# Attention maxima turned into rows on VectorE instead of TensorE, a reordered front, and one more up-projection inside the score loop

## The chip, the cores and the metric

One Trainium2 chip with 8 cores. Each core computes four of the 32 batches and holds all the weights; the cores exchange nothing. The metric is the device time in microseconds of the slowest core.

## The reference

```python
x = x + tanh(g_xattn[0]) * xattn(layernorm(x), ctx, ctx)   # x (32,56,128), ctx (32,1500,96)
x = x + tanh(g_ffn[0]) * moe(layernorm(x))                 # 8 experts, 128 -> 512 -> 128, top 2
# xattn: q = query@Wq+bq, k = key@Wk+bk, v = value@Wv+bv; 16 heads of 8
attn = softmax(einsum('bhqd,bhkd->bhqk', q, k) * 8**-0.5)
out = einsum('bhqk,bhkd->bhqd', attn, v) ... @ Wo + bo
# moe: gates = softmax(x@Wg+bg), kept for the top 2 and normalised
h = gelu(einsum('btd,edh->bteh', x, W1) + b1);  eo = h @ W2 + b2;  sum of gate * eo
```

## The kernel before

**Tiling.** A core has four batches of 56 tokens: 224 tokens in two tiles of 112, tile 0 being batches 0 and 1. The 1500 context rows of a batch are 12 tiles of 125, worked on in three groups g of four. Of a batch, 16 heads by 56 queries make 896 columns, which are seven blocks m of 128; blocks 0 to 3 hold the first half of the heads (n = 0), blocks 4 to 6 the second (n = 1).

**Stages of a batch.** The key product (`key`, line 1044, and for batches 2 and 3 the three matmuls of lines 1050 to 1053) gives the keys of a group. ScalarE (or GpSimd from batch 2 on) rounds them to `key_h`, ScalarE copies them whole to `key_full`, and GpSimd takes the difference `key_l` (line 550). A first pass of scores (`max`, line 1073) puts queries on partitions: VectorE reduces each result of 500 columns to one maximum (line 788). When a half's last group is reduced, `negate_max` (line 801) writes the negated maxima into column 0 of the zeroed `neg_max`. The job `row` turns them from a column over 128 partitions into a row: a matmul of each block with the identity on TensorE (line 1084) into a bank of PSUM, and one copy of one partition into row 96 of `q_quad`, on VectorE for batch 0 (`place_row`, line 808), on ScalarE after that (line 657). In the second pass (line 1130) that row is multiplied by a row of ones in `keys`, so that the scores of a unit arrive with the maximum taken off, and ScalarE takes their exponential (line 731). The `value` job (line 1095) makes the values of a group; `weigh` (line 1145) multiplies the probabilities of six units with them.

**Units and steps.** A unit is (batch, half n, tile t): 24 in a batch, 96 in all, in that order. Unit 12 is the first of half 1 of batch 0, unit 24 the first of batch 1. Units 0 to 11 need key copies by group of four tiles, unit 12 the whole second half.

**Order.** It is written by hand. Every engine goes through the same lists: `FRONT`, and then for each unit the letters of its step in `WORK`, where each letter takes the next job of its kind: m max, r row, k key, v value, w weigh, c rounding of the context (ScalarE), h up-projection of the first tile (line 1217), and a, d, p, y, t, l, g, s, b the steps of the first tile's attention output, second layer norm and gates. An engine skips the jobs it has no part in. GpSimd and SyncE have lists of their own. SyncE's queue holds, after the loads of the front, the key copies: three for each group of four heads (`copy_key_rows`, line 435), from `key_h`, `key_l` and `key_h`. Batch 0 has 18 of 62.5 KB, six for each group of tiles, and then six of 187.5 KB for half 1; the other batches have twelve of 187.5 KB, which are issued when `key_l` of the batch's third group is ready. Between them stand the loads of the fourth context and of W1 and W2. ScalarE's queue loads the third context (line 722) behind the copy of the values (0, 2).

**PSUM.** Three banks `scores_ps` for units, three `max_ps` for maxima (in the front, pairs of blocks take two banks), `pv_ps` and `misc_ps`. `FRONT_BANKS` says where a job of the front works.

**Front.** LayerNorm of the two tiles: statistics and the final scaling (line 778) on VectorE, the root on GpSimd (line 490). Six warm-up products, then the transposition of the normalised tile (line 1245), the queries (line 1251), and `FRONT`.

**Tail.** After the 96 units: the last six units' values, transposition of the sums (line 1157), the eighth up-projection, normalisation on VectorE, transposition of the heads (line 1164), the copy of `headsT` (line 837), the output projection (line 1170), the first tile's down-projections (`second`, line 1233), and the whole of the second tile's layer norm, gates and experts.

## Time and profile before

| | |
|---|---|
| median of 3 runs | 134.16 us (133.77 to 134.72) |
| the profiled execution | 134.24 us |
| its span, slowest core (core 3) | 132.4 us |
| spans of the 8 cores | 131.5 to 132.4 us |
| TensorE, matmul busy | 126.3 us (95%) |
| VectorE busy | 85.0 us (64%) |
| ScalarE busy | 84.6 us (64%) |
| GpSimd busy | 54.0 us (41%) |
| mean granted clock, all cores | 0.999 to 1.000 |
| DMA engines, queue of the SyncE and ScalarE loads | 50.8% of 16 engines' span |

The profile is of one execution, on its slowest core. A time in it counts from that core's first instruction; its span leaves out what lies around the program, so that the run's own time is 1.8 us longer. PE is TensorE, PEld its weight load, DVE VectorE, ACT ScalarE, POOL GpSimd, SPq and ACTq the queues on which SyncE and ScalarE issue DMAs. Busy shares are means over stages with different limits.

### The profile page before, as it was taken

Reading aid. Unit: us, or ns where it says so; the run is one execution under the profiler, and the core shown is the slowest. Engines: PE = TensorE matmul, PEld = TensorE weight load, DVE = VectorE, ACT = ScalarE, POOL = GpSimd, SP = SyncE. Lnnn points to the kernel's source line nnn. Section 1 sums busy time; section 2 is a strip of 40 time slices with the busy share of each in tenths; the row PEclk is TensorE's granted clock in tenths of the full one; section 3 lists DMA queues with packets and bytes.
Section 4 is the critical chain, followed back from the end, with each engine's and each line's share of the span. In section 5 each row is a group of like instructions: output and inputs, shape, how many; then the busy total and the mean of one; then the engine's idle time right before and its main releaser. Section 6 shows DMA issues by size and latency. Waiting matters only on the chain.

```text
span 132.4 us, 3822 instructions; the slowest of 8 cores (131.5 to 132.4 us)
## 1 busy us (share of the span) xinstructions
PE 126.3 (95%) x1508; PEld 110.9 (84%) x1508; DVE 85.0 (64%) x186; ACT 84.6 (64%) x178; POOL 54.0 (41%) x70
## 2 busy tenths in 40 slices
PE   6789999999999999999999999999999899999992
PEld 5547959778888898888888899889999799999992
DVE  5738967888785786857545864769532556666432
ACT  3339669767976689976848858975675780347300
POOL 7348686089898754986490010040000001400000
PEclk9999999999999999999999999999999999999999
DMA  3993459699998279979969988940000000000000
GB/s 85 175 241 74 98 109 255 140 199 234 210 221 188 90 150 199 234 165 242 267 169 207 225 192 194 264 181 5 0 0 5 0 0 5 0 2 17 5 0 17
DMA packets 5632, 16.77 MB, mean 127 GB/s; under 512 B 1327, under 2 KB 2956, under 8 KB 5614
## 3 DMA queue, kind: packets, MB, share of 16 engines
q1 hardware_dynamic: 5214, 15.68, 50.8%
q10 hardware_dynamic: 400, 0.85, 2.4%
q8 instruction: 12, 0.20, 0.6%
q14 instruction: 6, 0.05, 0.1%
HBM read 7.15 MB, written 0.11 MB: 55 GB/s over the span
## 4 chain that ended last, share of the span: by engine, by line
PE 89%; DMA 3%; POOL 3%; DVE 2%; ACT 1%; issue 1%; POOLq 0%
PE work_ps L1130 17%; PE work_ps L1073 15%; PE pv_ps L1145 14%; PE work_ps L1217 11%; PE work_ps L1233 11%; PE misc_ps L1095 7%; DMA x_nat<-x_dram 3%; PE misc_ps L1084 2%; PE pv_ps L1044 2%; PE work_ps L1044 1%; PE misc_ps L1050 1%; PE misc_ps L1053 1%; PE misc_ps L1051 1%; POOL key_l L550 1%; PE misc_ps L1157 1%; DVE xn L778 1%
## 5 line engine op out<-in xcount | busy, mean ns | idle before, releaser
L788 DVE TENSOR_REDUCE part_max<-work_ps 128x1 f32<-128x500 f32 (+1 forms) x78 | 52.4, 713 | 20.6 <-PE work_ps L1073 20.3
L731 ACT ACTIVATE prob_all<-work_ps 125x448 f32<-125x448 f32 x96 | 47.0, 545 | 12.9 <-PE work_ps L1130 12.3
L1130 PE MATMUL work_ps<-q_quad,keys 97*125 97x224 f32 x192 | 34.8, 284 | 0.1
L1130 PEld LDWEIGHTS work_ps<-q_quad,keys 97*125 97x125 f32 x192 | 29.8, 188 | 5.6 <-issue 2.5
L1073 PE MATMUL work_ps<-key_h,q_h 128*128 128x500 f32 x84 | 30.7, 410 | 0.6 <-POOL q_h L499 0.6
L1145 PE MATMUL pv_ps<-prob_all,val_gelu 125*17 125x112 f32 x768 | 21.5, 260 | 0.0
L1145 PEld LDWEIGHTS pv_ps<-prob_all,val_gelu 125*17 125x17 f32 x768 | 17.5, 97 | 2.5 <-ACT prob_all L731 1.1
L550 POOL TENSOR_TENSOR key_l<-key_full,key_h 128x500 fp32r<-128x500 f32 x12 | 15.0, 1256 | 6.6 <-ACT key_full L644 6.0
L1073 PEld LDWEIGHTS work_ps<-key_h,q_h 128*128 128x128 f32 x84 | 14.3, 191 | 2.9 <-issue 1.4
L1217 PE MATMUL work_ps<-x2T,w 128*128 128x112 f32 x128 | 16.4, 275 | 0.0
L1217 PEld LDWEIGHTS work_ps<-x2T,w 128*128 128x128 f32 x128 | 15.3, 192 | 0.2 <-issue 0.2
L490 POOL TENSOR_TENSOR rstd<-var_eps,minus_half 112x1 f32<-112x1 f32 x4 | 2.2, 550 | 31.2 <-DVE var_eps L773 31.2
L1095 PEld LDWEIGHTS misc_ps<-query_w,ctx_gelu 97*125 97x125 f32 x88 | 11.2, 187 | 0.5
L1095 PE MATMUL misc_ps<-query_w,ctx_gelu 97*125 97x128 f32 x88 | 11.6, 272 | 0.0
L925 DVE TENSOR_TENSOR ctx_gelu<-work_ps,later 128x448 f32<-128x448 f32 x8 | 5.0, 623 | 6.9 <-PE work_ps L1217 6.9
L917 DVE SCALAR_TENSOR_TENSOR x_out<-work_ps,gates_all,x_out 112x128 f32<-112x128 f32 x16 | 5.6, 349 | 5.9 <-PE work_ps L1233 5.8
L671 ACT ACTIVATE val_gelu<-misc_ps 125x512 f32<-125x512 f32 x11 | 6.6, 600 | 4.3 <-PE misc_ps L1095 4.0
L560 POOL TENSOR_TENSOR ctx_l<-ctx_gelu,ctx_h 97x500 fp32r<-97x500 f32 x6 | 7.5, 1259 | 3.7 <-ACT ctx_h L666 3.7
L513 POOL TENSOR_TENSOR q_quad<-q_mix,query_w 96x224 fp32r<-96x224 f32 x16 | 8.5, 559 | 1.1 <-ACT q_mix L716 1.1
L523 POOL TENSOR_TENSOR lexp<-euler,logit 112x8 f32<-112x8 f32 x2 | 3.3, 1650 | 12.2 <-DVE logit L867 12.2
L1233 PE MATMUL work_ps<-w,ctx_gelu 128*112 128x128 f32 x64 | 8.0, 274 | 0.1
L538 POOL TENSOR_TENSOR key_h<-key_full,zero 128x500 fp32r<-128x500 f32 x6 | 6.1, 1018 | 3.9 <-ACT key_full L644 3.9
(123 smaller groups left out, 146.4 us busy)
## 6 DMA issues: line engine op xcount, KB each, us to landing
keys<-key_h SPq DMA_DIRECT2D x28, 187.5 KB, 4.0
w<-W_dram SPq DMA_DIRECT2D x8, 512.0 KB, 8.3
keys<-key_l SPq DMA_DIRECT2D x14, 187.5 KB, 4.0
ctx_gelu<-ctxT_dram SPq DMA_DIRECT2D x2, 562.5 KB, 7.2
keys<-key_h SPq DMA_DIRECT2D x12, 62.5 KB, 2.4
ctx_gelu<-ctxT_dram SPq DMA_DIRECT2D x3, 187.5 KB, 5.6
ctx_gelu<-ctxT_dram ACTq DMA_DIRECT2D x1, 562.5 KB, 5.3
keys<-key_l SPq DMA_DIRECT2D x6, 62.5 KB, 2.5
```

The lines of the kernel that those rows point to most:

```text
L513: last = nc.gpsimd.tensor_tensor(out=q_quad[b % 2][0:3 * QR, g].rearrange("p (h q) -> p h q", q=NQ), in0=q_mix[:, g:g + 1, tokens].to_broa ...
L550: nc.gpsimd.tensor_tensor(out=key_l[b % 2][:, tiles].rearrange("c t p -> c (t p)"), in0=key_full[:, i % NG], in1=key_h[b % 2][:, tiles].re ...
L560: nc.gpsimd.tensor_tensor(out=ctx_l[:, i % 2], in0=ctxT[b % 2][:, GT * g:GT * g + GT].rearrange("c t p -> c (t p)"), in1=ctx_h[:, i % 2].b ...
L671: nc.scalar.activation(val[b % 2][:, GT * g:GT * g + GT, :, 0:2 * HD], bank_of(("value", b, g))[0:KP].rearrange("k (t p d) -> k t p d", t= ...
L731: nc.scalar.activation(prob_of(u), scores_ps[0:KP, u % SB, 0:HALF], ACT.Exp, scale=SCALE).then_inc(exp_done, 1)
L788: nc.vector.reduce_max(part_max[:, m0:m1, g], max_banks(b, i), AX_X).then_inc(max_reduced, 1)
L1073: last = mm(banks[:, m - m0], q_h[b % 2][:].rearrange("p h q -> p (h q)")[:, m * P:(m + 1) * P], key_h[b % 2][:, GT * g:GT * g + GT], star ...
L1095: last = mm(bank[0:KP, t * D:(t + 1) * D], ctxT[b % 2][:, GT * g + t], wv_rows, start=True, stop=True)
L1130: last = mm(scores_ps[0:KP, u % SB, (g % 2) * QN:(g % 2 + 1) * QN], keys[0:KS, b % 2, g, t], q_quad[b % 2][0:KS, g], start=True, stop=True)
L1145: last = mm(pv_ps[VW * j:VW * j + VC, r * PQ:(r + 1) * PQ], val[b % 2][:, t, J * r + j, :], prob_of(u)[:, j * PQ:(j + 1) * PQ], start=(t = ...
L1217: last = mm(bank[:, sl * TP:(sl + 1) * TP], w1[:, e, sl * P:(sl + 1) * P], x2T[:, t * TP:(t + 1) * TP], start=True, stop=True)
L1233: last = mm(second_bank(k), gelu[t][:, e, sl * TP:(sl + 1) * TP], w2[:, e, sl * D:(sl + 1) * D], start=(sl == 0), stop=(sl == SL - 1))
```

## The change

**Rows.** `neg_max` and a new `max_rows` have 32 columns a block. Behind each `negate_max` VectorE transposes the half in blocks of 32x32 into `max_rows`; the maxima then lie on partitions 0, 32, 64 and 96. Four copies of one partition (128 or 96 elements) take the place of the one copy from PSUM, on VectorE for batch 0 and on ScalarE for the others. TensorE's `row_job`, its bank and the rounded identity go.

**Front.** GpSimd's second root waits for the first scaling, and the ones of the values are set later. The first key product is split in two halves around the first transposition, a warm-up product there goes, the others have 192 columns for 208, `value (0,0)` stands ahead of the first maxima, and the other jobs are in another order and in other banks. The query weights are loaded in two parts, `wv` by itself. `q_quad_ready` counts halves. GpSimd spreads the second half of the heads of batch 1 before the third `key_l` of batch 1.

**Lists.** `WORK` is new throughout, among it key (1,2), which moves from step 6 to step 11 of batch 0. `EARLY` is 8: all up-projections of the first tile are in batch 3, and in the tail the first down-projection stands where the eighth was.

```diff
-    EARLY = 7
+    EARLY = 8
...
-    FRONT = [("max", 0, 0), ("query", 1), ("max", 0, 1), ("key", 0, 2), ("max", 0, 2), ("value", 0, 0),
-             ("max", 0, 3), ("select",), ("max", 0, 4), ("value", 0, 1), ("max", 0, 5), ("value", 0, 2),
+    FRONT = [("value", 0, 0), ("max", 0, 0), ("key", 0, 1), ("max", 0, 1), ("query", 1), ("max", 0, 2), ("key", 0, 2),
+             ("max", 0, 3), ("value", 0, 1), ("max", 0, 4), ("select",), ("max", 0, 5), ("value", 0, 2),
              ("key", 1, 0), ("row", 0, 0), ("key", 1, 1)]
     KEYS_BY_ACT = 2
-    FRONT_BANKS = {("key", 0, 0): "pv", ("key", 0, 1): "second", ("key", 0, 2): "pv", ("value", 0, 1): "pv",
-                   ("key", 1, 0): "first", ("key", 1, 1): "pv"}
-    WARM, WARM_COLS = 6, 208
+    FRONT_BANKS = {("key", 0, 0): "pv", ("value", 0, 0): "second", ("key", 0, 1): "pv", ("key", 0, 2): "second",
+                   ("value", 0, 1): "pv", ("key", 1, 0): "first", ("key", 1, 1): "pv"}
+    WARM, WARM_COLS = 6, 192
...
     WORK = [
-        ("m", "mv", "mm", "mvm", "", "m", "mk", "mmm", "wr", "cm", "", "mmv", "m", "cm", "mckm", "m", "wmm",
-         "k", "m", "mm", "wr", "mm", "m", "k"),
-        ("", "mm", "mwm", "", "mvmm", "", "", "mv", "mc", "c", "mmwrm", "mm", "", "kmc", "", "m", "wm", "m",
-         "km", "mm", "", "rmw", "", "k"),
-        ("m", "mm", "vmw", "mv", "m", "mm", "r", "wa", "m", "", "d", "mm", "pm", "wm", "", "v", "mm", "", "v",
-         "", "wy", "rm", "", "m"),
-        ("tm", "ml", "", "w", "mm", "", "m", "mw", "g", "gg", "hr", "h", "g", "w", "g", "h", "", "h", "", "h",
-         "", "s", "whb", "h")]
+        ("m", "", "mm", "vm", "m", "", "m", "m", "m", "mw", "mm", "rmkwcm", "m", "", "m", "mcvm", "m", "m",
+         "v", "mmm", "cr", "k", "mmw", "mm"),
+        ("mk", "m", "w", "m", "mk", "", "mrmm", "vmc", "mwm", "", "mcmv", "m", "mm", "ck", "m", "w", "mmm",
+         "", "k", "m", "rm", "mwm", "m", "m"),
+        ("vmm", "", "mkm", "w", "m", "", "am", "wr", "d", "mm", "m", "v", "m", "m", "pw", "m", "", "m", "m",
+         "m", "rw", "", "m", "v"),
+        ("m", "m", "v", "wy", "m", "m", "tm", "w", "lhr", "", "", "hg", "h", "h", "gg", "g", "w", "h", "gh",
+         "hs", "", "", "wb", "h")]
...
-        neg_max = sb("neg_max", [P, MT, P], F32R)
-        ident_r = sb("ident_r", [P, P], F32R)
...
+        neg_max = sb("neg_max", [P, MT, RB])
+        max_rows = sb("max_rows", [P, MT, RB])
...
+        def row_block(n, k):
+
+            return max_rows[RB * k:RB * k + 1, slice(*((0, MH), (MH, MT))[n])]
+
+        def row_place(b, n, k):
+
+            return q_quad[b % 2][SR:KS].rearrange("p g n -> p (g n)").rearrange("p (m k c) -> p m k c", k=P // RB, c=RB)[
+                :, slice(*((0, MH), (MH, MT))[n]), k]
...
+                    if g % 2:
+                        half.then_inc(q_quad_ready, 1)
...
-            for t in range(TILES):
-                root(0, t)
+            root(0, 0)
+            pool.wait_ge(ln_done[0], 1)
+            root(0, 1)
             pool.wait_ge(query_w_loaded, 16)
-            value_ones(0)
-            value_ones(1)
...
+            value_ones(0)
+            value_ones(1)
             spread_quads(0)
             spread_heads(1, 0)
-            for g in range(NG):
+            for g in range(2):
                 split_low(1, g)
+            spread_heads(1, 1)
+            split_low(1, 2)
...
-            spread_heads(1, 1)
...
-            act.dma_start(query_w[:], query_in).then_inc(query_w_loaded, 16)
+            first, end = QUERY_AT["wv"]
+            act.dma_start(query_w[:, 0:first], query_in[:, 0:first]).then_inc(query_w_loaded, 16)
+            act.dma_start(query_w[:, first:end], query_in[:, first:end]).then_inc(wv_loaded, 16)
...
             def row_job(b, n):
 
-                first, end = ((0, MH), (MH, MT))[n]
                 act.wait_ge(max_transposed, 2 * b + n + 1)
                 if b >= 2:
                     act.wait_ge(scored, units_of(b - 2))
-                nc.scalar.activation(q_quad[b % 2][SR:KS].rearrange("p g n -> p (g n)")[:, first * P:end * P],
-                                     misc_ps[0:KS - SR, 0:(end - first) * P], ACT.Copy).then_inc(rows_placed, 1)
+                for k in range(P // RB):
+                    last = nc.scalar.activation(row_place(b, n, k), row_block(n, k), ACT.Copy)
+                last.then_inc(rows_placed, 1)
...
-            nc.scalar.activation(ident_r[:], ident, ACT.Copy).then_inc(ident_ready, 1)
             copy_xnT(0)
             key_job(0, 0)
-            key_job(0, 1)
-            act.wait_ge(q_projected, 2)
-            nc.scalar.activation(q_full[:, TP:TOK], query_bank(1), ACT.Identity, bias=bq_c
-                                 ).then_inc(q_copied[1], 1)
-            for t in range(TILES):
-                act.wait_ge(q_copied[t], 1)
-            nc.scalar.activation(q_round[:], q_full[:], ACT.Copy).then_inc(q_rounded, 1)
             for job in FRONT:
+                if job == ("query", 1):
+                    act.wait_ge(q_projected, 2)
+                    nc.scalar.activation(q_full[:, TP:TOK], query_bank(1), ACT.Identity, bias=bq_c
+                                         ).then_inc(q_copied[1], 1)
+                    for t in range(TILES):
+                        act.wait_ge(q_copied[t], 1)
+                    nc.scalar.activation(q_round[:], q_full[:], ACT.Copy).then_inc(q_rounded, 1)
...
+                dve.wait_ge(neg_max_ready, 2 * b + n + 1)
+                if b >= 1:
+                    dve.wait_ge(rows_placed, 2 * b + n - 1)
+                nc.vector.transpose(max_rows[:, first:end].rearrange("p m c -> p (m c)"),
+                                    neg_max[:, first:end].rearrange("p m c -> p (m c)")).then_inc(max_transposed, 1)
 
             def place_row(n):
 
-                first, end = ((0, MH), (MH, MT))[n]
                 dve.wait_ge(max_transposed, n + 1)
-                nc.vector.tensor_copy(q_quad[0][SR:KS].rearrange("p g n -> p (g n)")[:, first * P:end * P],
-                                      misc_ps[0:KS - SR, 0:(end - first) * P]).then_inc(rows_placed, 1)
+                for k in range(P // RB):
+                    last = nc.vector.tensor_copy(row_place(0, n, k), row_block(n, k))
+                last.then_inc(rows_placed, 1)
...
-            for e in late[:-2]:
-                keep_hidden(0, e)
             finish_acc()
-            for e in late[-2:-1]:
-                keep_hidden(0, e)
             denominators(1)
             normalise(1)
-            keep_hidden(0, NE - 1)
...
+            def first_key_half(n):
+
+                half = slice(n * GT // 2, (n + 1) * GT // 2)
+                if n == 0:
+                    claim(("key", 0, 0))
+                    pe.wait_ge(ctx_part[0], 16)
+                    pe.wait_ge(ctx_ones_loaded, 32)
+                last = mm(bank_of(("key", 0, 0))[:, n * CK // 2:(n + 1) * CK // 2], wk_rows, ctxT[0][:, half],
+                          start=True, stop=True)
+                if n == 1:
+                    last.then_inc(k_projected, 1)
...
-            def row_job(b, n):
-                bank = claim(("row", b, n))
-                pe.wait_ge(neg_max_ready, 2 * b + n + 1)
-                if b == n == 0:
-                    pe.wait_ge(ident_ready, 1)
-                first, end = ((0, MH), (MH, MT))[n]
-                for m in range(first, end):
-                    last = mm(bank[:, (m - first) * P:(m - first + 1) * P], neg_max[:, m], ident_r[:],
-                              start=True, stop=True)
-                last.then_inc(max_transposed, 1)
...
+                    pe.wait_ge(wv_loaded, 16)
...
+                pe.wait_ge(*read_of(("key", 0, 2)))
...
-                    if n == 0:
-                        pe.wait_ge(q_quad_ready, b + 1)
+                    pe.wait_ge(q_quad_ready, 2 * b + n + 1)
...
+            first_key_half(0)
             transpose_x(0)
-            keep_warm()
+            first_key_half(1)
             project_queries(0)
-            key_job(0, 0)
             transpose_x(1)
-            key_job(0, 1)
...
-            for e in late[:-2]:
-                hidden(0, e)
             for v in range(len(units) - GROUP, len(units)):
                 value_unit(v)
-            for e in late[-2:-1]:
-                hidden(0, e)
             transpose_acc(1)
-            hidden(0, NE - 1)
+            second(0)
             transpose_heads(1)
-            second(0)
```

## Rows read from the trace of the kernel before

**Rows 1.** Chain of work that ended last: shares by line; then start, us, what.

```profile
by line: PE work_ps L1130 16.5%; PE work_ps L1073 15.0%; PE pv_ps L1145 14.5%; PE work_ps L1217 10.9%; PE work_ps L1233 10.8%; PE misc_ps L1095 7.4%; DMA x_nat<-x_dram 2.8%; PE misc_ps L1084 2.2%; PE pv_ps L1044 2.0%; PE work_ps L1044 1.3%;
...
24.92 0.85 PE misc_ps L1044 x2
...
30.83 0.88 PE misc_ps L1095 x8
...
31.71 0.46 PE work_ps L1130 x2
...
32.17 0.23 PE work_ps L1073
...
39.08 1.27 PE pv_ps L1145 x48
...
40.35 0.59 PE misc_ps L1084 x4
...
43.03 0.43 PE work_ps L1130 x4
...
103.33 0.88 PE work_ps L1217 x8
```

**Rows 2.** Busy time by stretch: each engine, granted clock, DMA share, GB/s.

```profile
26.00:32.00 6.00, 5.44 (x75) 4.55 (x75) 5.24 (x9) 3.91 (x9) 4.92 (x7) 1.00 1.02 219
...
40.00:60.00 20.00, 20.00 (x263) 17.20 (x252) 14.11 (x25) 16.24 (x34) 14.79 (x17) 1.00 0.76 170
```

**Rows 3.** Timeline: DMA issues of key copies and third context, unit 12.

```profile
11.69 0.58 SPq L435 DMA_DIRECT2D keys<-key_h  x1
...
17.39 0.36 ACTq L722 DMA_DIRECT2D ctx_gelu<-ctxT_dram  x1
...
31.69 0.29 PEld L1130 LDWEIGHTS work_ps<-q_quad,keys 97*125 97x125 f32 x2 [0.17 <-DMA keys<-key_h]
...
32.85 1.88 SPq L435 DMA_DIRECT2D keys<-key_h  x2
```

**Rows 4.** Landing: third context (L722), then key copies issued at 31.9, 32.9.

```profile
DMA to landing us min/median/max: 5.3/5.3/5.3
...
DMA to landing us min/median/max: 4.0/4.6/5.3
```

**Rows 5.** The same timeline, around the first score unit.

```profile
17.75 0.17 DVE L801 TENSOR_REDUCE neg_max<-part_max 128x4 fp32r<-128x12 f32 x1
...
18.73 0.68 DVE L808 CAST q_quad<-misc_ps 1x512 fp32r<-1x512 f32 x1 [0.82 <-PE misc_ps L1084]
...
19.53 0.29 PEld L1130 LDWEIGHTS work_ps<-q_quad,keys 97*125 97x125 f32 x2 [0.76 <-issue]
```

**Rows 6.** Timeline of the front: start, us, engine, line, what, idle before.

```profile
5.20 0.29 ACT L702 ACTIVATE ident_r<-key_w 128x128 fp32r<-128x128 f32 x1
...
5.34 1.09 POOL L490 TENSOR_TENSOR rstd<-var_eps,minus_half 112x1 f32<-112x1 f32 x2 [2.37 <-DVE var_eps L773]
...
5.93 1.03 DVE L778 TENSOR_SCALAR xn<-x_nat,mean_var,rstd 112x128 f32<-112x128 f32 x2
...
10.50 5.88 DVE L788 TENSOR_REDUCE part_max<-work_ps 128x2 f32<-128x1000 f32 x5 [1.31 <-PE work_ps L1073]
```

**Rows 7.** Timeline: GpSimd and VectorE around 27 to 30 us.

```profile
27.00 1.26 POOL L550 TENSOR_TENSOR key_l<-key_full,key_h 128x500 fp32r<-128x500 f32 x1 [4.91 <-ACT key_full L644]
...
29.11 0.94 POOL L499 TENSOR_TENSOR q_h<-q_full,query_w 128x448 fp32r<-128x448 f32 x1
...
29.24 0.90 DVE L933 TENSOR_SCALAR bo_gated<-later,gate_tanh 112x128 f32<-112x128 f32 x1
```

**Rows 8.** Timeline of the tail, from the last value units on.

```profile
107.39 0.14 PEld L1164 LDWEIGHTS misc_ps<-key_w,heads 112*128 112x128 f32 x1
...
108.11 0.26 DVE L837 COPY headsT<-misc_ps 128x112 f32<-128x112 f32 x1
...
108.42 0.47 PE L1170 MATMUL misc_ps<-later,headsT 128*112 128x128 f32 x2
```

23 lines of the change are left out of this document (7 added, 16 removed).

## The prediction

> **What bounds the kernel now.** I read the chain of work that ended last first. By its shares TensorE lines make up nearly all of it [rows 1], and in the middle of the kernel TensorE is busy in all of 20.00 us [rows 2]. A matmul taken out of the score loop is therefore worth its whole slot, unless something else becomes late. Then I looked for the stretches where something else does set the pace. Between 26 and 32 us TensorE is busy for 5.44 of 6.00 us, and there the DMA engines are full, with a share of 1.02 [rows 2]. The timeline shows why: unit 12 (batch 0, first tile of the second half) starts at 31.69 straight behind a wait for a key copy [rows 3]. The first of the 24 copies of batch 0 is issued at 11.69, so the last of them lands 20.0 us later. The 562 KB load of the third context, issued at 17.39 on ScalarE's queue, takes 5.3 us [rows 3, 4] and sits in front of copies 10 to 12. So there are three regions: the front (up to 19.53), batch 0 up to unit 24 (43.0), which key copies pace together with TensorE, and the rest, TensorE alone [rows 1, 5]. The granted clock is 1.00 in both stretches read, which is the 2.4 GHz level [rows 2].
>
> The sum is made against the profiled execution, 134.24 us with a span of 132.4 us; the median of the runs is 134.16, so it stands for them. A difference of about 1% is what a measurement of this kernel tells from none.
>
> **The rows (maxima as a row of q_quad).** Line L1084 goes from TensorE. It has 2.2% of the 132.4 us chain, 2.9 us, for eight jobs; the one shown with four matmuls has 0.59 [rows 1]. I count 0.5 for the first job (front), 0.6 for the one before unit 24, and 1.8 for those behind unit 24. What comes in their place is a VectorE transposition of 128 elements a partition, not in this trace. Below, the small reduction that precedes it takes 0.17 [rows 5]; above, a cast of 512 from PSUM takes 0.68 [rows 5]; a reduction of 1000 elements takes 1.18 (5.88 for five) [rows 6], so a fixed part near 0.1 and 1.1 ns an element give about 0.25, which I take. Eight of them lie on an engine that has room. Behind it stand four copies of one partition instead of one: on ScalarE a 128-column copy from SBUF takes 0.29 [rows 6]; four are between 0.3 (if they overlap almost wholly) and 1.2, and I take 0.9, against 0.6 for one, six times. ScalarE's queue behind them holds the exponentials; three score buffers and the other jobs of the step (0.23 a maximum, 0.88 a value job, 1.27 a group of value units [rows 1]) cover 0.3 more, so I cost it at nothing; without that cover it is 6 × 0.3 = 1.8 us.
>
> The Trainium skill speaks against this edit (VectorE: DVE Perf Modes, Rules for kernel authors): it sends a 128×128 transpose to TensorE where PSUM will do, and names VectorE only for 32×32 blocks. Only the first column of each block is wanted here, and its 311 ns for 128×128 bf16 on VectorE, used as an estimate, would move the sum by less than 0.1 us.
>
> **The front.** VectorE's first normalisation starts at 5.93 and the second ends at 6.96, while GpSimd's two roots run from 5.34 to 6.43 and the ones for the values behind them [rows 6]. An operation of that size should take 0.3; most of the excess is in the first. With the second root held back behind the first normalisation and the ones moved, xn of tile 0 is ready near 6.3 rather than 6.9. In between TensorE does the first half of the first key product (0.43), whose context is there by then. The transposition and the query product come 0.6 earlier; the second key half takes the place of one warm-up matmul of like length. key_h is then ready near 7.8, and the first pair of maxima waits only for q_h, near 8.6. The first reduction starts near 9.4 instead of 10.50 [rows 6]. Six reductions at 1.2 with small gaps bring neg_max to 16.6 instead of 17.75 [rows 5, 6]. Then, instead of 1.7 us through TensorE and a cast (17.75 to 19.42), 0.25 for the transposition and about 0.9 for four copies: rows at 17.9. TensorE, with all its jobs, is through at about 17.7, and the copy of key (1,0) out of its bank ends near 18.1. Unit 0 starts at 18.2 instead of 19.53, a lead of 1.3. Splitting the query load puts one more issue on ScalarE's queue, before it has anything else to do; the value weights are wanted at 7.5. I cost it at nothing, at 0.4 (one issue) if that is wrong.
>
> **Batch 0 up to unit 12.** The lead does not arrive as such. SyncE's copies start when key_l(0,0) is done, which follows q_full on GpSimd: 1.0 earlier, 10.7. The load of the third context is issued behind value job (0,2), near 16.3 instead of 17.39, and lands 5.3 later, 21.6 [rows 3, 4]; the copies for units 4 to 7 follow it by 0.8, so 22.4. The new list has only four maxima and one value job in the steps of units 0 to 3, 4 × 0.22 + 4 × 0.23 + 0.88 = 2.7 [rows 1], so unit 4 is wanted at 20.9 and waits 1.5. Units 4 to 7 hold 1.6 of work and ScalarE needs 1.9 for their exponentials: unit 8 near 24.4. Steps 8 to 11 hold 4 × 0.22 + 6 × 0.23 + 2 × 1.27 + 0.85 = 5.65 and 0.2 of changeovers: unit 12 at 30.3. Its copies, which landed at 31.7, land 1.0 earlier, at 30.7. Unit 12 starts at 30.7, 1.0 ahead.
>
> **Units 12 to 24.** Before: 12 × 0.22, 13 × 0.23, three keys of 0.69, two groups of 1.27 are 10.2, with the row 10.8, and the chain has 11.3 (31.71 to 43.03) [rows 1], so 0.5 of changeovers. After: 13 maxima, two value jobs, one key, one group, 9.35; with 0.5 it is 9.85, unit 24 at 40.5. The key product (1,2), however, moves from step 6 to step 11, near 28.0. From its start at 24.92 [rows 1] to the end of key_l at 28.26 [rows 7] it takes 3.3, and the copies of batch 1 can start at 31.3 instead of 28.3. The sixth of them, issued at 32.85, lands 5.3 later [rows 3, 4], 38.1, or 9.8 after the first; with an empty queue ahead somewhat less, 9.0 to 9.8. They land at 40.3 to 41.1, when unit 24 is ready. I take 40.8 for unit 24 against 43.0: a lead of 2.2. The second half of q_h for batch 1 (0.94 at 29.11 [rows 7]), for which TensorE waited ahead of unit 12, now comes ahead of key_l(1,2), and that wait is out of the sum of steps 8 to 11 above.
>
> **Unit 24 to the last value unit.** The list has moved work behind this point: two keys of 0.69, one maximum of 0.23 and the eighth up-projection of 0.88 [rows 1], 2.5 in all, less the 1.8 of the rows. So 0.7 of the lead is given back: 1.5 left. The copies of batches 2 and 3 also start some 2 us later against their units; before, TensorE waits for none of them, and I cost this at nothing, at up to 1 if their cover is thinner than 2.
>
> **The tail.** The eighth up-projection has left the gap between the head sums and their transposition; the first down-projection takes its place, and nothing is left to cover the copy of headsT. Before, the project matmul starts at 108.42, 1.03 after the transposition at 107.39, held by the 0.88 of the down-projection. After, it waits for the transposition's end and a copy of 0.26 that no keep_hidden delays: 0.65 after it [rows 8]. Gain 0.35.
>
> Sum: 134.24 − 2.2 + 0.7 − 0.35 = 132.4, 1.3% less.
>
> **Rivals.** *The copies of batch 0 do not move* (20%). If the DMA engines, full from 26 to 32, are what spaces them and not their start, unit 12 stays at 31.7 and unit 24 comes at 41.5. The share of 1.02 speaks for it; that copies 1 to 9 are far apart, one each 0.62, speaks against it. 134.24 − 1.5 + 0.7 − 0.35 = 133.1.
>
> *The ports between VectorE and GpSimd* (12%). The scaling of bo took 0.90, from 29.24 to 30.14, and ended just after GpSimd's 0.94 from 29.11 [rows 7]; so did the first normalisation [rows 6]. The four new copies from SBUF to SBUF for row (0,0) run while GpSimd spreads the quads. If each waits for one GpSimd operation (0.5 to 0.94), the row is placed 2 us later, unit 0 starts at 20.0, unit 4 at 22.7 instead of 22.4, and little of it gets past the copies: 132.4 + 0.4 = 132.8. The Trainium skill (SBUF — State Buffer, Who interferes with whom) calls this an exclusive lock on a shared port pair, held for the whole instruction, which the 0.90 agrees with; if it holds for these copies, this rival is what happens.
>
> *Copies no longer in the way* (8%). If they land as early as TensorE wants them, unit 24 comes at 18.2 + 9.9 + 9.35 + 0.9 = 38.4, and the end 2.4 earlier: 130.0.
>
> *The late key (1,2) costs more than the rest brings* (15%; the other side). One mechanism: ScalarE, with exponentials and copies ahead, and GpSimd pass it on late, and the copies of batch 1 start after 31.3. Every later microsecond is one at the end. From unit 24 at 42.6 on (copies starting at 33.1) the kernel is no faster; at 44.0 it is over 1% slower, 135.6, for which I give 5%. The three-step path has 3.3 now [rows 1, 7] and would need 5.1; against it speaks that its engines have little else there.
>
> **Chances.** The forecast has 45%, with its own range 131.5 to 133.0. Faster by over 1% (under 132.8): nearly all of it, the 8%, half of the port case and a quarter of the first rival, 0.62. Slower by over 1%: 0.05. Within 1%: 0.33. The range that leaves two in ten out is 131.0 to 134.0; it holds the bounds of the row copies' 0.3 and 1.2 as far as they reach the path.
>
> **What would show it.** Right: no L1084; the first reduction near 9.4; unit 0 near 18.2 and a wait for a key copy at unit 4; unit 12 at 30.7, unit 24 near 40.8; 0.5 us of idle TensorE between the last head transposition and the project matmul; clock still 1.00. Wrong: row copies of over 0.4 each, or behind GpSimd; TensorE waiting for ScalarE after step 20 of a batch; copies of batch 1 starting after 32.

## The result and the profile after

The changed kernel takes 139.19 us (median), the one before 133.97 on the same chip: a ratio of 1.0375, with a 95% interval of 1.0315 to 1.0434. It was forecast at 132.4. The profiled execution took 139.32 us and its slowest core, core 7, 137.3. Over all cores of the compared runs the median span is 135.2 us; of the kernel before it is 131.7. An execution in which the cores of one die run at a lower granted clock takes some per cent longer (one of the four of the changed kernel, 155.03 us); such ones, and those over 1.5% above the fastest of their kernel, are left out of every ratio, and the traces of e5_keys_behind, e7_tensor_rows and e10_pool_gaps are of executions that were left out.

Of the profile's page, matmul busy and granted clock in 40 slices of 3.4 us (9 is 90% or more):

```profile
PE   6799991499999999999999999999999979999993
...
PEclk9999999559999999999999999999999999999999
```

There is one hole in TensorE's work, in slices 7 and 8, and behind it the clock falls. Busy time by stretch (columns as in [rows 2]), core 7:

```profile
20.00:26.00 6.00, 1.23 (x3) 0.19 (x1) 5.81 (x6) 2.21 (x5) 5.60 (x7) 0.79 0.91 201
26.00:32.00 6.00, 5.94 (x29) 5.54 (x30) 2.96 (x5) 3.40 (x8) 0.00 (x0) 0.65 0.80 165
40.00:60.00 20.00, 20.00 (x251) 17.36 (x251) 15.64 (x29) 18.18 (x41) 17.96 (x22) 1.00 0.72 166
```

From 20 to 26 us TensorE works for 1.23 of 6.00 us, while VectorE (5.81) and GpSimd (5.60) are nearly full. From 26 to 32 it is full, but at a mean granted clock of 0.65: for 6.83 us the records have it at 0.5, the 1.2 GHz level, on every core. The 40 to 60 stretch is as before. The first stretch in the kernel before (core 3):

```profile
20.00:26.00 6.00, 6.00 (x42) 5.22 (x41) 4.97 (x8) 5.19 (x13) 1.95 (x2) 1.00 0.77 195
```

What TensorE waited for, in total, times, longest:

```profile
PE work_ps L1140 <- DVE q_quad L825: 4.8, 1, 4.8
...
PE pv_ps L1072 <- DMA ctx_gelu<-ctxT_dram: 0.9, 1, 0.9
...
PE misc_ps L1180 <- DVE headsT L854: 0.4, 1, 0.4
```

L1140 is the first score unit, L825 the row copy of `place_row`. The row's instructions and GpSimd's beside them, from the timeline of core 7:

```profile
20.14 0.31 DVE L818 STREAM_TRANSPOSE max_rows<-neg_max 128x128 f32<-128x128 f32 x1
20.49 5.42 DVE L825 CAST q_quad<-max_rows 1x128 fp32r<-1x128 f32 x4
...
19.30 2.12 POOL L521 TENSOR_TENSOR q_quad<-q_mix,query_w 96x224 fp32r<-96x224 f32 x4 [0.80 <-ACT q_mix L728]
21.38 0.94 POOL L507 TENSOR_TENSOR q_h<-q_full,query_w 128x448 fp32r<-128x448 f32 x1
22.28 2.43 POOL L559 TENSOR_TENSOR key_l<-key_full,key_h 128x500 fp32r<-128x500 f32 x2
24.66 0.93 POOL L507 TENSOR_TENSOR q_h<-q_full,query_w 128x448 fp32r<-128x448 f32 x1
...
21.52 4.16 DVE q_quad L825
```

The transposition takes 0.31. The four copies take 0.49, 0.51, 4.16 and 0.22: the third (the last line, a piece of the chain) starts 0.14 after GpSimd's spreading of the heads (L507) and ends 0.08 after the last of four GpSimd operations that follow each other without a gap. It has this length on every core. So the row is placed at 25.9, and unit 0 starts at 26.06; on core 5, whose front is 3 us earlier, at 22.89 instead of the 18.65 to 19.56 of the cores before.

A second thing shows on cores 1 and 7, which end 2 to 3 us behind the rest (136.9 and 137.3 for 133.9 to 134.8). The front of core 3, then of core 7 (TensorE):

```profile
5.87 0.77 PE L1072 MATMUL pv_ps<-ctx_gelu,key_w 97*128 97x250 f32 x2 [0.35 <-DMA ctx_gelu<-ctxT_dram]
6.47 0.26 PE L1255 MATMUL misc_ps<-key_w,xn 112*128 112x112 f32 x1
...
7.50 1.05 PE L1106 MATMUL work_ps<-query_w,ctx_gelu 97*125 97x128 f32 x8
...
3.71 1.81 PE L1249 MATMUL work_ps<-prob_all 128*128 128x192 f32 x5
6.38 1.17 PE L1072 MATMUL pv_ps<-ctx_gelu,key_w 97*128 97x250 f32 x2 [0.86 <-DMA ctx_gelu<-ctxT_dram]
7.35 0.39 PE L1255 MATMUL misc_ps<-key_w,xn 112*128 112x112 f32 x1
...
8.98 1.93 PE L1106 MATMUL work_ps<-query_w,ctx_gelu 97*125 97x128 f32 x8
...
11.55 1.82 PE L1054 MATMUL pv_ps<-ctx_gelu,key_w 97*128 97x500 f32 x2
```

The first key half (L1072) waits for the context and holds the transposition (L1255) behind it. On core 7 TensorE stands from the end of the warm-up products (3.71 + 1.81 = 5.52) to 6.38, and then eight value products take 1.93 us instead of 1.05: half the pace, until about 10.6 on core 1 and 13.2 on core 7, where two key products still take 1.82 (L1054; 1.00 on core 3). It must be the 1.2 GHz level. The column of the granted clock reads 1.00 there only because the trace of core 7 has no record of the clock before 13.19 (core 1: 10.57; the other cores: 4.5 to 7.5). Core 7 of e1_act_rows, further down, has the same slow products, and a record. Both from 8.2 to 11.6 us, the changed kernel first:

```profile
8.20:11.60 3.40, 3.40 (x15) 3.21 (x15) 0.96 (x2) 1.93 (x4) 2.08 (x2) 1.00 0.43 128
8.20:11.60 3.40, 3.40 (x15) 3.23 (x15) 0.96 (x2) 1.93 (x4) 2.22 (x2) 0.50 0.53 142
```

### The profile page after: what moved, and what is told of

It reads as the page before. It is cut to its first block, busy times and chain, and to the rows that moved or that the text cites. A ratio compares the mean times of both kernels' runs of the same rounds, so it can differ in the third digit from the quotient of the medians.

```text
span 137.3 us, 3797 instructions; the slowest of 8 cores (133.9 to 137.3 us)
## 1 busy us (share of the span) xinstructions
PE 127.0 (92%) x1480; PEld 112.1 (82%) x1480; DVE 91.6 (67%) x200; ACT 88.6 (65%) x195; POOL 53.1 (39%) x70
## 4 chain that ended last, share of the span: by engine, by line
PE 88%; DVE 6%; DMA 3%; SPq 1%; issue 1%
PE work_ps L1140 18%; PE work_ps L1095 16%; PE pv_ps L1155 15%; PE work_ps L1227 10%; PE work_ps L1243 10%; PE misc_ps L1106 6%; DVE q_quad L825 4%; DMA ctx_gelu<-ctxT_dram 3%; PE pv_ps L1072 1%; PE work_ps L1106 1%; PE pv_ps L1054 1%; PE misc_ps L1060 1%; PE misc_ps L1063 1%; PE misc_ps L1061 1%; DVE part_max L800 1%; PE misc_ps L1167 1%
## 5 line engine op out<-in xcount | busy, mean ns | idle before, releaser
L1140 PE MATMUL work_ps<-q_quad,keys 97*125 97x224 f32 x192 | 36.8, 289 | 4.8 <-DVE q_quad L825 4.8
L1140 PEld LDWEIGHTS work_ps<-q_quad,keys 97*125 97x125 f32 x192 | 31.7, 193 | 10.8 <-issue 7.4
L1095 PE MATMUL work_ps<-key_h,q_h 128*128 128x500 f32 x84 | 33.2, 434 | 0.0
L1095 PEld LDWEIGHTS work_ps<-key_h,q_h 128*128 128x128 f32 x84 | 15.6, 201 | 2.4 <-issue 1.4
L1106 PE MATMUL misc_ps<-query_w,ctx_gelu 97*125 97x128 f32 x80 | 11.0, 282 | 0.0
L1106 PEld LDWEIGHTS misc_ps<-query_w,ctx_gelu 97*125 97x125 f32 x80 | 10.4, 198 | 0.2
L507 POOL TENSOR_TENSOR q_h<-q_full,query_w 128x448 fp32r<-128x448 f32 x7 | 6.9, 995 | 3.1 <-DVE q_full L990 3.1
L1243 PEld LDWEIGHTS work_ps<-w,ctx_gelu 128*112 128x112 f32 x64 | 7.3, 177 | 0.2 <-issue 0.2
```

The costliest lines, as they stand in the source:

```text
L507: nc.gpsimd.tensor_tensor(out=q_h[b % 2][:, heads8, :], in0=q_full[:, tokens].rearrange("p (a q) -> p a q", a=1).to_broadcast([P, HEADS // ...
L1095: last = mm(banks[:, m - m0], q_h[b % 2][:].rearrange("p h q -> p (h q)")[:, m * P:(m + 1) * P], key_h[b % 2][:, GT * g:GT * g + GT], star ...
L1106: last = mm(bank[0:KP, t * D:(t + 1) * D], ctxT[b % 2][:, GT * g + t], wv_rows, start=True, stop=True)
L1140: last = mm(scores_ps[0:KP, u % SB, (g % 2) * QN:(g % 2 + 1) * QN], keys[0:KS, b % 2, g, t], q_quad[b % 2][0:KS, g], start=True, stop=True)
L1243: last = mm(second_bank(k), gelu[t][:, e, sl * TP:(sl + 1) * TP], w2[:, e, sl * D:(sl + 1) * D], start=(sl == 0), stop=(sl == SL - 1))
```

## The experiments

Three causes are to be told apart: VectorE's copies held by GpSimd's operations (the theory), copies of one partition that are slow by themselves, and the new front and lists. The runs e2_pool_hold and e1_act_rows repair the row in two ways.

### Who holds the copy

**e2_pool_hold.** GpSimd does not start its run of four before the row is placed.

```diff
             spread_quads(0)
+            pool.wait_ge(rows_placed, 1)
             spread_heads(1, 0)
```

> The changed kernel, VectorE still copies, but GpSimd waits for the row of batch 0, half 0, before it spreads the heads of batch 1, so that no GpSimd operation follows the quads until the row is placed. Theory (starvation by GpSimd): the third copy takes 0.25 us instead of 4.16, unit 0 comes about 4 us earlier; GpSimd's later work (key_l of batch 1) starts some 1 us earlier than it would behind a 5.4 us wait but up to 1 us later than in the run with ScalarE's copies; time within 0.5 us of that run, near 134.7. Rival (VectorE's copies are slow by themselves): the third copy still takes over 2 us, and the time is above 139.2, since GpSimd now stands too.

132.58 us, 0.988 of before (0.983 to 0.994): 6.6 us better than the changed kernel for one wait, and 2 us better than the 134.7 expected. Timeline of core 1:

```profile
18.79 1.48 DVE L826 CAST q_quad<-max_rows 1x128 fp32r<-1x128 f32 x4
...
20.35 0.94 POOL L507 TENSOR_TENSOR q_h<-q_full,query_w 128x448 fp32r<-128x448 f32 x1 [0.63 <-DVE q_quad L826]
```

The third and fourth copy now take 0.22 each, and the clock stays at 1.00 on all cores. Only GpSimd's start was changed, so it was GpSimd that held VectorE.

**e12_hold_later** and **e13_hold_two** have the same wait one and two operations later.

> As e2_pool_hold, but GpSimd waits for the first row one operation later, behind the spreading of the heads of batch 1 (0.94 us). Theory (the copy that has not begun when GpSimd starts is held until GpSimd's run of operations ends, here a run of one): the third copy takes 1.0 to 1.2 us for 0.25, unit 0 comes 0.7 to 0.9 later than in e2_pool_hold (18.4 on its fast cores), 19.2, and the time is 132.6 to 133.6. Rival (it was a rule per operation, each copy waits for one): with one operation the third copy takes about 1.0, and the fourth is free, so this run is the same; it then differs only in that four operations in the changed kernel should have cost one each to the copies, which they did not.

> As e12_hold_later, but GpSimd waits for the first row behind two operations (heads of batch 1, 0.94 us, and one key_l, 1.24 us), which are issued into each other with no gap. Theory (the copy gets its turn only when GpSimd's run ends): the third copy takes 0.88 + 1.23 = 2.1 us and the fourth 0.25, TensorE waits 2.6 to 3.0 us ahead of unit 0, unit 0 - first transposition = 14.4 us (12.55 with GpSimd waiting at once, 13.2 with a run of one, 17.0 in the changed kernel). Rival (it gets in after the first operation here, and only more than two or the last spreading blocks it): third copy 0.9.

The third copy takes 0.88 us behind one operation and 2.08 behind two, on all eight cores. e13_hold_two, timeline of core 6:

```profile
17.47 3.34 DVE L826 CAST q_quad<-max_rows 1x128 fp32r<-1x128 f32 x4
...
18.36 0.94 POOL L507 TENSOR_TENSOR q_h<-q_full,query_w 128x448 fp32r<-128x448 f32 x1
19.26 1.23 POOL L559 TENSOR_TENSOR key_l<-key_full,key_h 128x500 fp32r<-128x500 f32 x1
```

Behind runs of 0, 1, 2 and 4 operations the copy takes 0.22, 0.88, 2.08 and 4.16: behind a run it ends each time 0.07 to 0.09 after the run's end. The times were 133.14 (0.991 of before, 0.986 to 0.996) and 135.23 in a single run.

**e10_pool_gaps** keeps the order of the changed kernel and lets GpSimd wait, after each of the four, for its own end.

```diff
             spread_heads(1, 0)
+            pool.wait_ge(q_h_ready, 2)
             for g in range(2):
                 split_low(1, g)
+                pool.wait_ge(k_l_ready, NG + g + 1)
             spread_heads(1, 1)
+            pool.wait_ge(q_h_ready, 3)
             split_low(1, 2)
```

> The changed kernel (VectorE copies, GpSimd does not wait for the row), but behind each of GpSimd's four operations that follow the quads GpSimd waits for that operation's own end, so that they are no longer issued into each other; between two of them a gap of some 0.1 to 0.2 us is left. Theory A (VectorE's copy gets its turn only when GpSimd has nothing running, and a short gap is enough): the third copy ends with the first of the four, about 1 us, unit 0 comes 3 us earlier than in the changed kernel, time 133.5 to 134.5. Theory B (in a gap of that size GpSimd still goes first): 4.2 us as before, time 139.

135.37 us, 1.005 (0.9995 to 1.011). A gap of 0.08 us is enough for the third copy (0.88); the fourth then meets the next `key_l` and takes 1.30. Theory A, but I had forgotten that the fourth copy pays as well, and so came out a microsecond too low; the clock also falls behind the wait on five of the eight cores of the trace.

**e1_act_rows.** ScalarE copies the rows of batch 0 too.

```diff
-                elif job[0] == "row" and job[1] >= 1:
+                elif job[0] == "row":
                     row_job(*job[1:])
...
-                elif job[0] == "row" and job[1] == 0:
-                    place_row(job[2])
```

> The changed kernel with one thing different: the row copies of batch 0 are made by ScalarE too, not by VectorE. Theory (VectorE's copies from SBUF to SBUF are starved by GpSimd's back-to-back operations, 4.16 us for the third of four): the four copies take 1.26 us, unit 0 comes about 4 us earlier on every core (near 18.9 on cores 3 and 5, near 22 on core 7), the granted clock does not fall behind it, and the time is 139.2 - 4.5 = 134.7, between 133.7 and 135.5. Rival (a copy of one partition into q_quad is slow whoever makes it, because the tile or its DMA neighbours are busy): ScalarE's copies take as long, time 139. Rival (the rows are not what costs, the front and the list are): the wait goes, the time stays above 137.

133.73 us, 0.998 (0.994 to 1.001). ScalarE's copies are not held; but they stand behind the two copies of key (1,0) in its queue (core 1):

```profile
17.20 0.58 ACT L657 ACTIVATE key_full<-work_ps 128x500 f32<-128x500 f32 x1
17.80 1.26 ACT L670 ACTIVATE q_quad<-max_rows 1x128 fp32r<-1x128 f32 x4
...
PE work_ps L1138 <- ACT q_quad L670: 1.7, 1, 1.7
```

TensorE still waits for 1.7, and the clock falls behind that wait on three of eight cores of the trace; on a fourth, core 7, the low level lies in the front (8.2 to 11.6).

### What the wait and the clock cost

**e3_filled_gap.** Thirteen idle products go into the gap ahead of unit 0.

```diff
+    FILLERS = 13
...
+            pe.wait_ge(max_reduced, FIRST_PAIRS)
+            for i in range(FILLERS):
+                keep_warm()
             for u, (b, t, n) in enumerate(units):
                 score_unit(u)
```

> The changed kernel with thirteen warm-up products (about 4.2 us on TensorE, results not used) put ahead of unit 0, where TensorE stands for 4.8 us while the row is copied. The row is as late as before. Theory (two costs: the wait of about 4.3 us, and the fall of the granted clock to 0.5 for 6.83 us behind it): the clock stays at 1.00, unit 0 stays where it is, unit 24 comes 1 to 2.5 us earlier, and the time falls to 137.0 - 138.2. Rival (the clock falls for another reason): it falls again and the time stays at 139. Rival (behind the wait the key copies of batch 1 pace, not TensorE): the clock stays up and the time moves by less than 0.5.

136.09 us, 1.014 (1.008 to 1.019), 0.9 below the window. Busy time by stretch, core 1; the copies still take 5.44:

```profile
20.00:26.00 6.00, 5.38 (x33) 4.92 (x32) 5.09 (x5) 1.89 (x5) 4.70 (x5) 1.00 0.79 192
26.00:32.00 6.00, 6.00 (x82) 5.24 (x81) 5.64 (x11) 4.82 (x12) 0.00 (x0) 1.00 0.80 161
```

The row is as late, the clock stays up behind it on all eight cores, and 3.1 us come back. By the median spans over all cores: changed kernel 135.2, gap filled 132.3, GpSimd held 129.6, so 2.9 for the fall of the clock and 2.7 for the wait. These medians also hold more or fewer cores with the slow front. Without them, from the first transposition to the end, the median core of the three traces has 127.9, 125.9 and 123.0: the fall of the clock costs 2.1 us and the wait 2.8.

### The rows, the lists and the late key

**e4_rows_alone.** The kernel before with only the rows changed.

> The kernel before with the rows alone changed (transposition on VectorE, four copies of one partition, VectorE for batch 0), the old front, lists and tail. Theory (starvation): the copies of the first row stand again next to GpSimd's work of batch 1, so unit 0 is 2 to 5 us late and the time is 136 to 139, against 134.0 before. Rival (only the new order on GpSimd, four operations back to back, makes the copies slow): copies of 0.3 to 0.5 us, unit 0 near 19, TensorE saves the 1.8 us of row matmuls behind unit 24, time 132 to 133.

135.92 us median, 1.006 of before (1.001 to 1.012) in the compared runs. The first row's copies take 1.29, since GpSimd happens to stand for 0.64 after one operation:

```profile
17.49 1.29 DVE L819 CAST q_quad<-max_rows 1x128 fp32r<-1x128 f32 x4
...
17.06 0.94 POOL L506 TENSOR_TENSOR q_h<-q_full,query_w 128x448 fp32r<-128x448 f32 x1
18.63 2.47 POOL L557 TENSOR_TENSOR key_l<-key_full,key_h 128x500 fp32r<-128x500 f32 x2 [0.64 <-ACT key_full L651]
...
PE work_ps L1130 <- ACT q_quad L664: 2.5, 3, 1.2
```

Both expectations missed. The copies are fine, yet the rows bring nothing: with the old lists TensorE waits on every core 2.5 us in three places for ScalarE's row copies. It seems that the matmuls that are gone were cover for them; that was not tried by itself.

**e7_tensor_rows.** The changed kernel with the rows of before (and two letters of a step swapped).

> The changed kernel with the rows as before: TensorE turns them by a matmul with the identity, one copy of one partition out of PSUM on VectorE for batch 0, on ScalarE after that; front, lists and tail as changed (two letters of one step are swapped, since the row's bank asks for it). Theory: the copy from PSUM is not starved (0.7 to 1.0 us), unit 0 comes near 19.5, no clock fall; TensorE pays eight row jobs again, 2.9 us in all, of which 2.4 behind unit 0. Against the run in which GpSimd waits (132.6) it is 1.5 to 2.5 slower, 134.1 to 135.1, so about the kernel before. Rival (the front and the lists lose by themselves): over 136.

141.43 us, 1.049 (1.040 to 1.059), 6 us over the window, where the rival (front and lists lose by themselves) had put it. Not the copy: unit 0 comes 12.14 us after the first transposition on core 3, 0.4 sooner than in e2_pool_hold, with GpSimd running. But TensorE's row job now waits for maxima, and others for its bank (core 3):

```profile
PE work_ps L1140 <- DMA keys<-key_h: 1.5, 1, 1.5
...
PE misc_ps L1043 <- DVE q_quad L814: 1.0, 1, 1.0
PE misc_ps L1095 <- DVE neg_max L807: 1.0, 1, 1.0
```

On this core the clock also falls behind the first of these waits (0.60 from 24 to 28 us); on core 1, where it does not, the waits between units 0 and 24 are 3.5 us in all. From unit 24 to unit 95 core 3 needs 63.25 us against 60.05. With e4_rows_alone this shows that rows and lists are one change: each without the other loses.

**e9_key_at_six.** In e2_pool_hold, key (1,2) goes back to step 6 (`"m"` becomes `"mk"`, `"rmkwcm"` becomes `"rmwcm"`).

> The kernel in which GpSimd waits for the first row (e2_pool_hold), with key (1,2) back at step 6 of batch 0, where the kernel before has it. Theory (the late key sets when the copies of batch 1 start, 30.8 to 32.4, but TensorE does not wait for them, since no wait for a copy shows ahead of unit 24): the copies of batch 1 start up to 3 us earlier, on queues that are full with those of batch 0; unit 12 comes 0 to 1 us later, since TensorE has 0.4 more to do before it and its copies may land later; unit 24 moves by less than 0.5 and the time stays within 132.3 and 133.2. Rival (the late key holds unit 24 up): unit 24 near 38.5 and time 131.0 to 132.0.

133.99 us, 0.996 (0.992 to 1.001). The copies of batch 1 start at 26.8 to 29.0 instead of 30.7 to 32.5, and unit 24 is not earlier for it: 33.95 us after the first transposition on core 0, against 33.56. So the late key holds nothing up. It does not help either: with key (1,2) at step 6 TensorE waits up to 0.9 for a copy at unit 12 and without it does not, but unit 12 comes as late. The time is over my window (132.3 to 133.2); three of the eight cores of the trace have the slow front of core 7, which may be why.

**e8_early_seven.** In e2_pool_hold, the eighth up-projection returns to the tail.

```diff
-    EARLY = 8
+    EARLY = 7
...
             transpose_acc(1)
+            hidden(0, NE - 1)
+            transpose_heads(1)
             second(0)
-            transpose_heads(1)
             project(1)
```

> The same kernel as e2_pool_hold with the eighth up-projection back in the tail, between the two transpositions, as in the kernel before, and the first down-projection behind it. Theory (the prediction's last term: what leaves the score loop, 0.88, comes back in the tail, less what it covers there, so that having it in the loop gains 0.35): the last unit comes 0.9 earlier, the tail is 1.2 longer, time 132.6 + 0.35 = 132.95, within 132.7 and 133.3. Rival (the gaps of the tail hold it for nothing): time 131.7 to 132.4.

132.84 us, 0.989 (0.984 to 0.994), no difference from e2_pool_hold in time. The median core is 0.5 faster (129.1), not slower: in the new list the eighth stands behind unit 95 as well, so nothing ahead of unit 95 changes. In the tail it stands between the two transpositions, the first down-projection comes behind the second transposition, and the 0.4 wait for `headsT` is gone (28.7 us from unit 95 to the end, against 29.3). So the place that the change gives the eighth up-projection loses half a microsecond.

### The front's slow cores

**e5_keys_behind** and **e6_warm_seven** change the start of e2_pool_hold's front: the key halves behind the query product; or seven warm-up products for six.

> The kernel of the run in which GpSimd waits for the first row (e2_pool_hold), with the front's start as in the kernel before: first transposition, one warm-up product, query product, and only then both halves of the first key product. Theory (the first key half, which waits for the context's transfer, stands ahead of the transposition, so a core whose context lands late starts late, and behind that idle time its TensorE runs at half pace for 2 to 4 us): the first transposition comes at 5.9 to 6.2 on all cores where x is in time, against 5.86 to 6.99 now, every core has the same matmul spacing, the spread of the cores' spans falls under 1.2 us (1.7 now), and the time falls from 132.6 to 131.8 - 132.3; the fast cores lose 0.3 to 0.6 because the first keys come later. Rival (the late cores are late because x or the weights land late): the spread stays, time 132.6 to 133.0.

> The same kernel (e2_pool_hold) with seven warm-up products for six: TensorE works until about 5.95 instead of 5.31, so the idle time ahead of a late context is 0.64 shorter. Theory (it is the idle time ahead of the first key half that leaves the next matmuls at half pace): the spacing of the key halves is 0.22 to 0.3 on nearly all cores, the slowest core gains about 1 us, the fast ones lose up to 0.5, and the time is 131.8 to 132.6. Rival (the late context alone counts, not the pace behind it): nothing gained on the slow cores, 0.5 lost on the fast, time 132.6 to 133.1.

133.63 us (0.994, 0.990 to 0.997) and 133.73 (0.996, 0.993 to 0.999): neither gains, and both expectations of the time missed. In both traces no core has the half-pace value job, as expected; unit 95 starts on the median core 0.5 and 0.3 later than in e2_pool_hold. What else they lose is at the very end: the last store of the output, issued at the same moment behind unit 95, lands 1.6 us later on every core of e2_pool_hold, but 2.7 to 3.4 later on three cores of e5 and five of e6. None of the other traces of these kernels shows it, and its cause stays open. So these two runs agree with the reading of the front and say nothing sure on its worth.

**e11_key_between** has the order transposition, key half, query, key half, transposition.

> The kernel of e2_pool_hold with the front's start in this order: first transposition, first half of the first key, query product, second half, second transposition. The first transposition waits for x alone, and the key half fills the 0.5 us in which ScalarE copies the transposed tile. Theory (the late cores of the changed kernel are those on which TensorE stood idle for the context and then worked at half pace): first transposition at 5.9 to 6.2 on all cores, first reduction 8.9 to 9.4 on the fast ones, at most 9.8 where the context is late (10.9 now), time 131.8 to 132.5. Rival (a late context holds the query product as it held the transposition): same spread as now, 132.6 to 133.

132.69 us, 0.990 (0.987 to 0.994), just over the window and no better than e2_pool_hold. The transposition comes at 5.95 on all cores, the first reduction at 9.0 on seven. Core 0 has it at 11.05, at half pace with hardly a wait for the context: TensorE stood only for the half microsecond between the warm-up products and 5.96. So the half pace does not need the key half ahead of the transposition.

**e14_best** adds e8's tail to it.

> e11_key_between (GpSimd waits for the first row; front starts transposition, key half, query, key half) with the eighth up-projection back between the two transpositions of the tail. Theory (the two changes are independent: the front start takes late cores away, and the up-projection fills a gap of 0.5 us in the tail in which TensorE waits for the sums): median core span 129.0, time 132.2, between 131.7 and 132.6, ratio to before 0.985. Rival (the up-projection in the tail costs what the loop saves): 132.7 to 133.0.

133.08 us median, over the window; in the compared runs 0.988 (0.983 to 0.994). The median core is at 129.05 as expected, but four of eight cores of the trace have the half pace, and the slowest core sets the time.

**e15_first_row_tensor.** In e14_best row (0,0) alone goes over TensorE and PSUM, and GpSimd doesn't wait.

```diff
...
+            def first_row():
+                bank = claim(("row", 0, 0))
+                pe.wait_ge(neg_max_ready, 1)
+                for m in range(MH):
+                    last = mm(bank[0:RB, m * P:(m + 1) * P], neg_max[:, m], ident, start=True, stop=True)
+                last.then_inc(max_transposed, 1)
...
```

> e14_best, but row (0,0) alone is turned by TensorE (four products with the identity, in float32) into a bank of PSUM and copied by one VectorE operation of 512 elements, and GpSimd does not wait for it. Theory (a copy out of PSUM is not held by GpSimd: 0.68 us in the run with all rows on TensorE): unit 0 comes 12.1 to 12.5 us after the first transposition (12.7 in e14_best), no clock fall, the row products (0.7 to 1.2 us) lie where TensorE waits anyway, and GpSimd's work of batch 1 comes 1 us earlier: time 131.5 to 132.4, up to 0.4 under e14_best. Rival (copies of batch 0 pace units 4 to 12 anyway): same time as e14_best within 0.3. Rival (the row products hold up key (1,0) or (1,1) in TensorE's queue): unit 0 later than in e14_best, time above 132.6.

132.44 us, 0.990 (0.987 to 0.994). The copy out of PSUM beside the first of GpSimd's four operations, core 2:

```profile
19.93 0.68 DVE L829 CAST q_quad<-misc_ps 1x512 fp32r<-1x512 f32 x1 [1.30 <-PE misc_ps L1112]
...
19.90 0.94 POOL L509 TENSOR_TENSOR q_h<-q_full,query_w 128x448 fp32r<-128x448 f32 x1
```

It takes the 0.68 of [rows 5]. It starts 0.03 behind GpSimd's operation, ends 0.23 before it, and isn't held. As a time it is the same as holding GpSimd: unit 0 comes 12.85 after the first transposition on core 0, not the 12.1 to 12.5 expected (12.73 on core 2 of e14_best).

**e16_row_warm_seven** is that with seven warm-up products.

> e15_first_row_tensor with seven warm-up products for six, so that TensorE works until 5.6 to 5.95 us, when the first transposition's input is ready, and no longer stands from 5.31 to 5.95. Theory (cores on which TensorE stood idle there are now and then left at half pace until about 10.5 us: two of eight in the trace of e15, four of eight in that of e14, none in e6 with seven products): no core with a half-pace value job (spacing 0.21 for 0.11 us), first reduction 8.9 to 9.3 on all cores, median core span 129.0, mean of the slowest core 130.0 for 130.7, time 131.6 to 132.2. Rival (the half pace comes at random, or from the wait for the context behind the transposition): the same share of late cores, time 132.3 to 132.8.

131.76 us, 0.984 (0.980 to 0.989): the best of all, within the window; its interval still overlaps that of e15_first_row_tensor. No core of its trace is at half pace; the median core is the same (129.1), and the slowest core's mean falls from 130.7 to 130.05. Front of its slowest core, 7:

```profile
3.72 2.19 PE L1265 MATMUL work_ps<-prob_all 128*128 128x192 f32 x7
...
7.80 1.05 PE L1122 MATMUL work_ps<-query_w,ctx_gelu 97*125 97x128 f32 x8
```

That it is the filled time and not chance is likely, not proven. The traces of the changed kernel and of its variants with six warm-up products have 13 times eight cores, of which 25 are at half pace. Of the 20 on which TensorE did not stand behind the warm-up products none is slow; of the 69 on which it stood for over 0.3 us, 24 are. With seven products (e6_warm_seven, e16_row_warm_seven) it is none of 16, on four of which it still stood for 0.38 to 0.63. But two of the 13 traces have no slow core, and neither has e5_keys_behind, where TensorE stands for 0.43 to 1.14 us on every core and a warm-up product follows the transposition.

## Why the prediction was wrong

**The step that failed** is the one on the first row: "rows at 17.9", from "about 0.9 for four copies". They took 5.42. The forecast had this as a rival, the ports between VectorE and GpSimd, at 12%. The trace had shown the case it needed: a 0.90 us scaling that ended just behind a 0.94 us GpSimd operation [rows 7]. What it says, VectorE's copies held by GpSimd's operations, is what happened, and its price was wrong in two terms.

- "Each waits for one GpSimd operation", 2 us in all. A copy that starts behind GpSimd's waits until GpSimd stands, 4.16 us for a run of four. I had left the order of GpSimd's list out: after the change the spreading and two `key_l` followed each other with their inputs long ready.
- "+0.4, little of it gets past the copies." With unit 0 at 20.0 that may hold; at 22.9 on core 5 it does not, and unit 4 came at 27.38 (22.4 in the forecast, 22.7 in the rival), in part because the clock is low there.

A third term was in no case: the clock. Behind TensorE's wait of 4.8 us it is low and costs 2.1 us more (2.9 by the median spans). With the wait this is 4.9 us (5.6). Against the median core of before (131.7) e2_pool_hold is at 129.6, so the rest of the change had brought 2.1.

**The rest of the working** can be read from e2_pool_hold, where the row is not held. Core 0 there and core 0 of the kernel before, whose x landed about equally early:

| | before | forecast, as a difference | e2_pool_hold |
|---|---|---|---|
| unit 0 | 18.65 | −1.3 | 18.41 (−0.24) |
| unit 12 | 30.97 | −1.0 | 29.81 (−1.16) |
| unit 24 | 42.15 | −2.2 | 39.42 (−2.73) |
| unit 95 | 101.91 | −1.5 | 99.47 (−2.44) |
| end of span | 131.54 | −1.85 | 128.77 (−2.77) |

- *Front.* The lead of 1.3 at unit 0 was read on core 3, where the first transposition was at 7.04; on most of the others it was at 5.95 to 6.19, in the kernel before too. Most of the lead was that one core's late x. With 5.95 as the base, "0.6 earlier" for the transposition is 0.1. From there core 0 has its first reduction 0.5 sooner (2.99 us for 3.47), as meant, but from the reduction to unit 0 it needs 9.56 for 9.09: even when not held the four copies take 1.48, not 0.9, and the first two (0.49 and 0.51) run beside GpSimd's quads. That the first key half needs the context and now stands ahead of the transposition was missed; it puts the transposition at 7.35 on core 7. So was the half pace, which is on one core in four and makes the way from the transposition to unit 0 up to 2.3 us longer (18.71 on core 7, 16.44 on core 3); e11_key_between and e14_best have it without that order. Against a slowest core of 132.4 before, e2_pool_hold's slowest averages 130.65, so of 2.1 us on the median core 1.75 reach the time.
- *Batch 0.* Unit 12 was forecast at 30.7 and came at 29.8. It was to wait for its key copies; it does not, and the copies hold units 4 and 8 instead (0.27 each on core 0, up to 0.9 on others; the forecast had 1.5 at unit 4). Units 12 to 24 took 9.61 for 9.85. The key (1,2), weighed as the slower rival at 15%, did no harm (e9_key_at_six).
- *Behind unit 24.* "0.7 given back" was 0.3 (60.05 against 59.76). The parts are right: between these units stand two keys, one maximum and one up-projection more (seven for six; the eighth of the new list and the seventh of the old stand behind unit 95), and the 17 matmuls of the rows are gone. TensorE is full in both. What the sum lacked is that the maxima go by faster: from one to the next matmul it is 0.248 us for 0.264 (core 0), 0.7 over 46 of them, of which the other jobs give 0.3 back.
- *The four ScalarE copies*, "at nothing", were hidden in the new lists, 1.26 us a row for the 0.9 taken. In the old lists TensorE waits 2.5 for them (e4_rows_alone; the forecast's price without cover was 1.8): the cover lies in where the list puts the row.
- *Tail*: gain 0.35 forecast, 29.63 to 29.30 measured, 0.33. But an up-projection of 0.88 has left this stretch, so 0.55 of it came back, 0.4 as the wait for `headsT`: with the eighth between the transpositions the stretch is 28.73 (e8_early_seven).

With the row not held the kernel takes 132.58 (e2_pool_hold), near the forecast of 132.4. That is luck in part: core 0 gains 2.77 for the 1.85 forecast, and the slow front of other cores takes the surplus away again. The row I had priced from durations of instructions alone, and left what runs beside it to a rival.

The Trainium skill (SBUF — State Buffer, Who interferes with whom) says that a VectorE cast in a two-port mode and GpSimd exclude each other, and that whoever issues first has the ports for the whole instruction. The 0.88 with a run of one agrees; the 4.16 goes beyond a single instruction. By the Trainium skill (VectorE: DVE Perf Modes, Mode 2×_2P) a two-port mode for one tensor needs its operands in SBUF; the copy out of PSUM, which was not held (0.68), agrees.

## What to carry to other kernels

When a short VectorE copy from SBUF to SBUF comes onto the critical path, lay GpSimd's list beside it and count the whole run of operations that can follow without a gap, not one. In this kernel a wait on GpSimd, or a source in PSUM, removed it. Price a hole in TensorE's work by the wait and by the slower clock behind it, and read leads of a front on several cores before taking them for the kernel's own.
